# Storing q and k as two parts instead of three, and reading the repeated part twice

### What is the reference?

```python
def _L0_attn_a_ref(x, Wqkv_w, Wqkv_b, conv_w, conv_b, out_w, out_b):
    # x: (8, 512, 256), 16 heads of 16 channels
    qkv = x @ Wqkv_w.T + Wqkv_b
    q, k, v = (qkv[:, :, 0], qkv[:, :, 1], qkv[:, :, 2])
    ctx = _causal_attn(q, k, v)
    conv_out = conv(ctx_c, conv_w, width 3, padding 1) + conv_b
    q2 = conv_out.transpose(0, 2, 1).reshape(b, s, NUM_HEADS, HEAD_DIM)
    ctx2 = _causal_attn(q2, k, v)
    return ctx2.reshape(b, s, d) @ out_w.T + out_b
```

### What does the change do?

Each unit of q and k is stored as two parts, high and low, in one transfer, and the second transfer of the high part is dropped (the waits for a store count 16 instead of 32). The attentions load each row tile in two transfers, one that fills 32 rows and one that fills 16: for q the pair is high and low and the single one is high again; for k the pair is high, read twice by a broadcast, and the single one is low. The order of the 48 rows on the chip changes alike for q and k.

```diff
-            nc.dram_tensor(n, [B * KT, TERMS, P, S], F32, kind="Internal").ap() for n in ("q_parts", "k_parts", "q2_parts")]
+            nc.dram_tensor(n, [B * KT, SPLITS, P, S], F32, kind="Internal").ap() for n in ("q_parts", "k_parts", "q2_parts")]
...
-            act.wait_ge(self.s_stored[u], 32 * b)
+            act.wait_ge(self.s_stored[u], 16 * b)
...
     def store(self, sp, b, u):
         dest, m = self.dest[u]
-        both, again = (slice(1, 3), 0) if u >= KT else (slice(0, 2), 2)
         sp.wait_ge(self.s_lo, self.units * b + u + 1)
-        sp.dma_start(dest[KT * b + m, both].rearrange("s p t -> p s t"),
+        sp.dma_start(dest[KT * b + m].rearrange("s p t -> p s t"),
                      self.parts[u][:, :, :].bitcast(F32)).then_inc(self.s_stored[u], 16)
-        sp.dma_start(dest[KT * b + m, again], self.parts[u][:, 0, :].bitcast(F32)).then_inc(self.s_stored[u], 16)
...
-    COUNT = 2 * TILES
+    COUNT = 4 * TILES
...
         for i in range(TILES):
             rows = src[:, first + i * ROWS_OUT:first + (i + 1) * ROWS_OUT, :]
-            sp.dma_start(dst[r][TILE * i:TILE * i + ROWS, :, :].rearrange("c h t -> c (h t)").bitcast(F32),
-                         rows.rearrange("s (d h) t -> d s (h t)", h=PER_TILE)).then_inc(self.s_loaded[r], 16)
+            if dst is self.q:
+                pair, single = rows.rearrange("s (d h) t -> d s (h t)", h=PER_TILE), rows[0]
+            else:
+                high = rows[0].rearrange("(d h) t -> d (h t)", h=PER_TILE)
+                pair, single = high.unsqueeze(1).broadcast_to([HD, SPLITS, PER_TILE * S]), rows[1]
+            for at, part in ((0, pair), (SPLITS * HD, single.rearrange("(d h) t -> d (h t)", h=PER_TILE))):
+                to = dst[r][TILE * i + at:TILE * i + (ROWS if at else SPLITS * HD), :, :]
+                sp.dma_start(to.rearrange("c h t -> c (h t)").bitcast(F32), part).then_inc(self.s_loaded[r], 16)
```

More of the change, by code:

```diff
@@ L231, in store @@
         dest, m = self.dest[u]
-        both, again = (slice(1, 3), 0) if u >= KT else (slice(0, 2), 2)
         sp.wait_ge(self.s_lo, self.units * b + u + 1)
-        sp.dma_start(dest[KT * b + m, both].rearrange("s p t -> p s t"),
+        sp.dma_start(dest[KT * b + m].rearrange("s p t -> p s t"),
                      self.parts[u][:, :, :].bitcast(F32)).then_inc(self.s_stored[u], 16)
-        sp.dma_start(dest[KT * b + m, again], self.parts[u][:, 0, :].bitcast(F32)).then_inc(self.s_stored[u], 16)
     def stores(self):
-        return [(s, 32 * B) for s in self.s_stored]
+        return [(s, 16 * B) for s in self.s_stored]
 def split_weights(act, dve, raw, hi, lo, s_raw, need, s_hi, s_lo, at):
@@ L561, in load_early @@
             for s in out.s_stored:
-                sp.wait_ge(s, 32)
+                sp.wait_ge(s, 16)
             self.load(sp, 0, i)
```

### What does the profiler show before the change?

The page is one execution under the profiler, slowest core; times in us unless marked ns, Lnnn a source line. Parts: engine busy times, 40 slices in busy tenths (PEclk is TensorE's granted clock), DMA queues, the critical chain, the costliest instruction groups (busy, mean ns, idle before and its releaser), DMA issues. The chain is left out here.

```text
span 1520.5 us, 32063 instructions
## 1 busy us (share of the span) xinstructions
PE 1372.5 (90%) x10532; PEld 1014.4 (67%) x10532; DVE 975.5 (64%) x1899; ACT 764.5 (50%) x1267; POOL 254.9 (17%) x504
## 2 busy tenths in 40 slices
PE   5969999998899999998988689999799998699998
PEld 4756655555577665555557578888578777478886
DVE  5747886777523787777759756656566666544544
ACT  2323775666622476666653345555343534155554
POOL 4100111122110122222223300100222211300000
PEclk9986998999999699999998899999899999699999
DMA  8995676777476466677742000000000000000000
GB/s 285 376 380 150 159 182 148 177 189 188 114 237 211 97 160 169 170 178 183 177 116 92 29 0 1 1 0 0 4 1 1 1 0 1 1 14 15 28 28 28
DMA packets 103592, 163.09 MB, mean 107 GB/s; under 512 B 11296, under 2 KB 53920, under 8 KB 102240
## 3 DMA queue, kind: packets, MB, share of 16 engines
q1 hardware_dynamic: 102624, 161.29, 38.0%
q0 software_dynamic: 896, 0.92, 0.3%
HBM read 94.01 MB, written 67.63 MB: 106 GB/s over the span
## 5 line engine op out<-in xcount | busy, mean ns | idle before, releaser
L872 DVE TENSOR_REDUCE block_max<-bank 128x4 f32<-128x512 f32 x640 | 408.7, 683 | 127.3 <-PE bank L929 126.2
L846 ACT ACTIVATE attn_probs<-bank 128x512 f32<-128x512 f32 x640 | 347.5, 598 | 223.6 <-PE bank L929 222.0
L936 PE MATMUL bank<-k,q 48*128 48x512 f32 (+3 forms) x1024 | 320.5, 408 | 22.6 <-PEq L278 12.4
L949 PE MATMUL bank<-q,k 49*128 49x512 f32 (+3 forms) x1024 | 301.9, 377 | 26.6 <-issue 15.3
L1311 ACT ACTIVATE spare<-bank,ffn_bias_e,ffn_share 128x512 f32<-128x512 f32 x256 | 198.9, 779 | 190.2 <-PE bank L1405 165.1
L1405 PE MATMUL bank<-xt_sb,ffn_w 128*128 128x512 f32 (+1 forms) x1024 | 288.0, 404 | 6.4 <-POOL rounded L1289 6.4
L1349 DVE TENSOR_TENSOR spare<-spare 128x512 f32<-128x512 f32 x224 | 154.2, 691 | 175.8 <-ACT spare L1311 175.7
L949 PEld LDWEIGHTS bank<-q,k 49*128 49x128 f32 x1024 | 168.5, 196 | 131.3 <-ACT attn_probs L846 96.6
L1405 PEld LDWEIGHTS bank<-xt_sb,ffn_w 128*128 128x128 f32 x1024 | 195.4, 193 | 51.8 <-POOL rounded L1289 6.6
L929 PE MATMUL bank<-later,pick 64*128 64x128 bf16 (+2 forms) x1280 | 206.8, 247 | 0.0
L936 PEld LDWEIGHTS bank<-k,q 48*128 48x128 f32 x1024 | 175.0, 203 | 38.5 <-DVE block_max L872 20.0
(11 more groups left out here) (148 smaller groups left out, 1573.7 us busy)
## 6 DMA issues: line engine op xcount, KB each, us to landing
k<-k_parts SPq DMA_DIRECT2D x128, 192.0 KB, 3.9
q<-q_parts SPq DMA_DIRECT2D x128, 192.0 KB, 3.9
attn_v<-v_ones SPq DMA_DIRECT2D x64, 256.0 KB, 3.9
weighed<-attn_raw SPq DMA_DIRECT2D x64, 256.0 KB, 2.0
q_parts<-qkv_out_parts SPq DMA_DIRECT2D x16, 512.0 KB, 5.9
k_parts<-qkv_out_parts SPq DMA_DIRECT2D x16, 512.0 KB, 5.5
v_ones<-qkv_v SPq DMA_DIRECT2D x8, 1024.0 KB, 7.4
spare<-weighed SPq DMA_DIRECT2D x32, 256.0 KB, 3.6
```

The source lines that it names most:

```text
L846: act.activation(probs[r % 2][:, u, :], exp_bank[exp_bank_of(r, u)][:, :], ACT.Exp, scale=SCALE).then_inc(s_exp_read, 1)
L872: dve.tensor_reduce(out, blocks, AX.X, ALU.max).then_inc(s_max_read, 1)
L936: pe.matmul(max_bank[bank_of(u)][:, c:c + w], q[r][at:at + ROWS, h, qt * P:(qt + 1) * P], k[r][at:at + ROWS, h, 0:w], start=(c == 0), stop ...
L949: pe.matmul(exp_bank[exp_bank_of(r, u)][:, c:c + w], k[r][at:at + ROWS + 1, h, kt * P:(kt + 1) * P], q[r][at:at + ROWS + 1, h, kt * P:S], ...
```

### What were the times without the change?

| what | value |
|---|---|
| median of three runs | 1522.95 us |
| profiled execution, time | 1522.05 us |
| profiled execution, span of the trace | 1520.5 us |
| TensorE matmul (PE) busy | 1372.5 us, 90% |
| VectorE (DVE) busy | 975.5 us, 64% |
| ScalarE (ACT) busy | 764.5 us, 50% |
| DMA moved | 163.09 MB, 107 GB/s over the span |
| stores of q and k in the projection | 32 of 512 KB and 32 of 256 KB |
| stores of the second q | 16 of 512 KB and 16 of 256 KB |
| loads of k and of q in the two attentions | 128 and 128, of 192 KB each |

### What happened to the run time?

New time over old: 1.014, so slower.

The kernel with the change takes 1549.84 us (median of four runs, 1534.54 to 1552.87); the kernel before takes 1521.53 us (median of four, 1515.01 to 1527.49). The medians lie 28.3 us apart; the ratio is 1.014, with a 95% interval of 1.0093 to 1.0188, so the change made the kernel slower, by some 14 to 29 us. Ratios and intervals are taken over the fast runs alone, those within 1.5% of the fastest of their kernel, and are not the quotient of two medians.

A forecast was written before the change was run, and what follows sets the result against it. The prediction took SyncE's stores and the full DMA engines to bound the projection, and TensorE, 93% busy, the attention. It summed 1523 - 14 (projection) - 1 (convolution) + 3 (waits) = 1511 us, range 1497 to 1542.

The forecast's parts named there:

- 14 us gained: Projection: fewer SyncE stores make TensorE the limit; idle before attention shrinks from 12.4 to some 4 us, 5 us earlier return.
- The 1 us expected of the convolution: Convolution: a gain of 1 us, since its store backlog is far smaller than the projection's.
- hides in the wait for the shifts: Inside attention: the k pair of issues, 1.26 us, becomes four, 2.5 us, at no cost because SyncE waits for the shifts.
- the last q transfer of before at 8.0 us into a group of 8.4: Attention loads: estimated landing of the last q before the change; a group's loads must land within one group's time, about 8.4 us.
- The slack that the prediction saw: Attention groups: almost no slack left after the change, as q starts 1.3 us later but should land faster.
- the small transfers were said to land faster than 3.9 us: Attention q loads: transfers of 64 KB instead of 192 KB should land faster than the present 3.9 us.
- strongest way to the slower side: Attention: small transfers still take 3.9 us, TensorE waits in every group, kernel takes 1549 us; slower by over 0.5%: 0.26.
- its price for the attentions, 41 us: Attentions, in the slower case: TensorE waits 0.7 us in each of some 58 groups, 41 us.
- The allowance of 3 us for waits: Attention: 3 us added to the forecast for TensorE's waits on q loads, given almost no slack.

### Why was the prediction wrong?

**The main cause.** The change put more transfers into SyncE's in-order row between the store of a weighed result and the landing of the last q load, and in the attentions that row, not the transfers' speed, has to fit into one group of TensorE's work. From the first k issue of a group to the last landing the row took 7.2 us on average before and 8.0 us after; TensorE's waits for it grew from 24.8 to 44.3 us, and the two attention stages lost 23.0 and 19.1 us, while the projection gave back 12.0. (Some 10 us of the 23.0 are a lower clock at the attention's opening, taken up below.) With the split loads alone, on the stores of before, the kernel took 1574.14 us beside 1531.8, the whole loss without the gain. With two transfers of 16 bytes a group added to the kernel before, which touch no load and take 0.86 us of SyncE, it took 1556.59 beside 1531.8. With the changed kernel's third transfers of k, or of q, left out, so that two issues a group go, it took 1492.67 or 1495.77 beside 1527.97.

**What was right: the projection.** SyncE's stores were said to set the end of that stage, and TensorE to become its limit with 14 us gained. Its busy time in 60:90 rose from 26.00 to 30.00 us, the idle time before the first score matmul fell from 12.44 to 4.87 us, and the attention began 12.0 us earlier (113.4 to 101.4 us). The 1 us expected of the convolution did not show: its matmuls lie within 69.4 us before and 69.2 us after.

**The step that failed: "hides in the wait for the shifts".** The prediction let k's two more issues disappear in a wait of SyncE for the shifts. There was almost no such wait. The waits of SyncE's queue in the first attention of the kernel before, from 150 us on (total us, times, longest):

```profile
SPq L762 <- ACT attn_raw L841: 90.6, 30, 7.1
SPq L753 <- POOL shift_rows L804: 9.3, 9, 1.7
```

SyncE waited for the shifts 9 times, 9.3 us in some 30 groups, 0.3 us a group; its long wait is the one ahead of k, for the weighed result. So k's issues start when that wait ends, not when the group begins, and on average all but 0.3 us of the 1.25 us went on to the shifts and to q behind them. The prediction put the last q transfer of before at 8.0 us into a group of 8.4 and does not say from what; counted from SyncE's store of the weighed result, the last q had landed after 8.5 us on average before and 9.4 us after, and TensorE already waited 24.8 us for loads before the change. The slack that the prediction saw was not there.

**The q loads: nearly as said.** q's issues take 2.5 us instead of 1.3, and the small transfers were said to land faster than 3.9 us. They do: from the first q issue to the last landing it is 1.9 + 2.6 = 4.5 us, before 0.6 + 3.9 = 4.5 us. By this sum of medians the q part adds nothing and the k part adds the 1.25 us; no run splits the loss between the two.

**The side that came true, in part by luck.** The prediction's strongest way to the slower side, 1549 us, is within a microsecond of the measured 1549.84, and its price for the attentions, 41 us, is near the 42.1 measured. But it let the small transfers keep a landing of 3.9 us and TensorE wait 0.7 us in each group; the landing fell to 2.6 to 3.0 us, TensorE's waits grew by 19.5 us in all, in about every second group, and more than half of the 42 us is clock.

**What the prediction left out: the clock.** About 26 us of the 42 came at a lower granted clock (over the attentions 0.92 and 0.91 before, 0.88 and 0.88 after). In one group TensorE waited 2.32 us for a late q load, and the clock then fell from 1.00 to 0.50 and was back within 12 us after that wait began. The Trainium skill, "TensorE: Matmul & The Clock Gate", section "HAM oscillation — how this bites in real kernels", describes waits for DMA that bring the half clock behind them; the trace agrees in kind, by the 0.50 just given. The allowance of 3 us for waits was thus too small twice: in the waits and in what a wait can draw behind it. Some 10 of the 26 us lie elsewhere, in the first 50 us of the first attention, where the changed kernel was granted 0.50 and the one before 0.71 at the same busy time.

**What stays open.** Why the clock stayed low in those first 50 us is not shown. Only one run of the changed kernel has a profile; the kernel with the split loads alone lost as much with 0.71 there, so the loss does not rest on it. Without the third transfers of one operand the attentions were faster than before, by 24 and 19 us. From the first k issue to the last landing they needed 0.2 to 0.3 us less than before (6.9 us instead of 7.2) and TensorE's waits fell to 17.7 and 19.7 us, which fits the same cause; that the lighter load of the DMA engines (share 0.52, before 0.67) has a part in it beyond the shorter landings was not tested apart. How much of the loss is k's half and how much q's stays open too: the kernels that split only one of the two loaded the rows in another order and became over 300 us slower by that.

### What carries over to other kernels?

A queue that issues in order is a resource with its own time: before one transfer becomes two, count its issues between the wait at their head and the deadline at their end, and read from the queue's own waits whether there is slack, since a wait further ahead hides nothing behind it. Bytes saved in one stage can be paid for with issues in another. Where the matmul engine runs without slack, price a short wait at more than its length, by what the clock does behind such waits in the trace at hand; here 19.5 us of added waits went with 42 us of added time, of which some 10 us lay elsewhere.

### What did the runs show of the hardware?

- Between 64 and 192 KB the cost of an issue to SyncE hardly depended on the bytes: 0.66 us each for k's transfers of 128 and 64 KB (2.62 us for four), 0.70 us for those of 192 KB (1.40 for two). Transfers of 16 bytes took 0.36 us (0.71 for two).
- The landing followed the bytes only in part: 3.9 us at 192 KB (at a DMA share of 0.67), 2.8 us at 128 KB and 2.6 us at 64 KB (at 0.52) for q.
- Loading the same rows part by part instead of channel by channel, with one of q and k split, made the v loads behind them land in 10.7 and 11.6 us instead of 3.9, and the kernel 20 to 22% slower than before (1841.56 and 1864.34 us beside 1531.8).
- After a wait of TensorE of 2.32 us the granted clock fell to 0.50; the 512-column score matmul took 0.47 us just after the wait and 0.77 us 4 us later.
- A busy TensorE was not always granted the full clock: it was busy for 48.34 of the first 50 us of the changed kernel's attention and had 0.50 throughout, while the kernel before had 0.71 at 48.17 us.
